# Expert outputs scattered into four regions in two interleaved chains, with the shared expert computed at the change-over

### What does this kernel compute?

```python
# 1. linear attention, 32 heads of 64, with a decay per head, RMS norm, sigmoid gate
x = layernorm(x + (sigmoid(x @ gate_w.T) * rmsnorm(attn)) @ out_w.T)
# 2. mixture of experts: 64 experts of inner width 96, 6 per token
scores = sigmoid(x @ gate_w);  topk_ids = grouped_topk(scores + bias);  w = normalised * 2.5
y      = sum over the 6 experts of  w_e * ((silu(x @ Wg_e) * (x @ Wu_e)) @ Wd_e)   # at most 48 tokens per expert
shared = (silu(x @ ws_gate) * (x @ ws_up)) @ ws_down
out = layernorm(x + y + shared)
```

### Which lines change?

The sums get four regions (expert number modulo 4), and scatters form two chains: pair p waits only for pair p - 2. Regions 2 and 3 start as zeros; region 1 starts as `x1`, stored per sequence, and region 0 as the shared expert's rows. The shared expert is computed in 16 units, one per sequence, at the change-over: `x1` split into two float16 halves is stored per sequence and loaded again, three float16 products make gate and up, and the rows go straight to region 0. The pair loop is written out without hardware loops, its index columns are used in place, and the ring of expert weights has 16 places instead of 8. The end reads four regions per chunk; ScalarE issues the stores of the output.

```diff
+REGIONS = 4
-RING = 8
+RING = 16
+XRING = 8
...
+            def store_x1(b):
+                sp.wait_ge(s_x1, b)
+                sp.dma_start(x1_t[bass.ds(b - 1, 1)].rearrange("o p t n -> (o p) t n"), xr[:, :, 0:HID]).then_inc(s_x1r, 16)
+            def store_split(b):
+                sp.wait_ge(s_x1l, b)
+                sp.dma_start(x1_split[bass.ds(b - 1, 1)].rearrange("o p n -> (o p) n"),
+                             x1hl[:, :, :, :].rearrange("p w c n -> p (w c n)")).then_inc(s_x1s, 16)
...
+TAIL = ["g0 g1", "d0 g2 d1 g3 d2 g4 d3", "", "d4", "g5 g6 d5 g7 d6 d7", "", "g8 g9 d8 g10 d9 g11 d10", "",
+        "d11 g12 g13 d12 d13 g14 g15 d14 d15"]
...
+            def unit_gate_up(j):
...
+                for s in range(2):
+                    last = group(pGU[j % 2][0:FF, s * T:(s + 1) * T],
+                                 [((wshh, wshl)[w][:, c, s * FF:(s + 1) * FF], units[j][:, t, c, :])
+                                  for c in range(NC) for w, t in PASSES])
+                last.then_inc(s_ugu, 1)
+            def unit_down(j):
+                pe.wait_ge(s_ush, j + 1)
+                wait(pe, s_uev, j - 1)
+                for t in range(NT):
+                    last = group(pUD[j % 2][:, t * HID:(t + 1) * HID], [(us[0:FF, j % 2, t * P:(t + 1) * P], wsd[:, :])])
+                last.then_inc(s_udn, 1)
...
+            def unit_store(j):
+                act.wait_ge(s_udn, j + 1)
+                wait(act, s_ust[j % UEV], 16 * (j // UEV))
+                nc.scalar.activation(ue[j % UEV], pUD[j % 2][:, :], ACT.Copy).then_inc(s_uev, 1)
+                act.wait_ge(s_uev, j + 1)
+                act.dma_start(shared_t[j], ue[j % UEV].rearrange("p (t n) -> p t n", t=NT)).then_inc(s_ust[j % UEV], 16)
...
             def transpose_tokens(p, r):
-                for c in range(NC):
-                    nc.tensor.transpose(pT[r % 2][:, SH + c * P:SH + (c + 1) * P], x1s[:, r, c * P:(c + 1) * P], ident[:, :])
...
             def gate_up(p, r):
-                for s in range(2):
-                    last = group(pH[r % 2][0:FF, SH + s * P:SH + (s + 1) * P],
-                                 [(wsh[:, c, s * FF:(s + 1) * FF], sxT[:, r % 2, c, :]) for c in range(NC)])
...
             def down(p, r):
-                nc.tensor.matmul(pDn[r % 2][:, SH:SH + HID], sh[:, r % OUTBUF, :], wsd[:, :], start=True, stop=True)
...
-                    wait_apart(pool, s_pool_passed, (s_wo, p + 1), (s_sc, 16 * p))
-                    nc.gpsimd.indirect_dma_start(sums[:, :], bass.IndirectOffsetOnAxis(ap=scol[:, r:r + 1], axis=0),
-                                                 wo[:, r % OUTBUF, :], None, compute_op=ALU.add).then_inc(s_sc, 16)
+            def scatter(p):
+                pool.wait_ge(s_wo, p + 1)
+                wait(pool, s_sc[p % 2], 16 * (p // 2))
+                nc.gpsimd.indirect_dma_start(sums[:, :], bass.IndirectOffsetOnAxis(ap=sidx[:, p:p + 1], axis=0),
+                                             wo[:, p % OUTBUF, :], None, compute_op=ALU.add).then_inc(s_sc[p % 2], 16)
...
-            for c in range(FINALS):
-                sp.dma_start(f0[c], parts[0][c]).then_inc(s_fl[c], 16)
-                sp.dma_start(f1[c], parts[1][c]).then_inc(s_fl[c], 16)
+            regions = sums[0:REGIONS * TOK, :].rearrange("(r c p k) n -> c p r k n", r=REGIONS, p=P, k=FIN)
+            for lane in range(2):
+                sp.wait_ge(s_sc[lane], 16 * (PAIRS // 2))
             for c in range(FINALS):
+                sp.dma_start(fin[c], regions[c]).then_inc(s_fl[c], 16)
```

More of the change, by code:

```diff
@@ L228, in block_kernel @@
[L228 to L237, removed]
+        late = 2 * in_w * PAIR_W
+        units = [xe[:, j, :] for j in range(UNIT_EARLY)]
+        units += [W[:, late + j * 2 * NC * T:late + (j + 1) * 2 * NC * T] for j in range(SEQS - 1 - UNIT_EARLY)]
+        units = [u.rearrange("p (w c n) -> p w c n", w=2, c=NC) for u in units] + [x1hl[:, :, :, :]]
@@ L239, in block_kernel @@
+        us, uu = q32, k32
+        ue = [xh[:, :].bitcast(F32), xl[:, :].bitcast(F32), gt[0][:, :], gt[1][:, :]]
+        CHUNK = REGIONS * FIN * HID
+        fin = []
+        for area, words in ((W32, NQ * (QW + GW)), (D1, NQ * QH * T), (Wo32, NQ * OW), (flat, 2 * PREP)):
+            fin += [area[:, i * CHUNK:(i + 1) * CHUNK].rearrange("p (r k n) -> p r k n", r=REGIONS, k=FIN)
+                    for i in range(words // CHUNK)]
+        assert len(fin) >= FINALS
         pA, pB, pC, pO = [ctx.enter_context(nc.psum_tensor(n, [P, 512], F32)) for n in ("pA", "pB", "pC", "pO")]
@@ L278, in block_kernel @@
         s_mask, s_w = sem("s_mask"), sem("s_w")
-        s_tile = [sem(f"s_tile{i}") for i in range(RING)]
-        s_sho = sem("s_sho")
+        s_wshh, s_wshl = sem("s_wshh"), sem("s_wshl")
+        s_x1h, s_x1l = sem("s_x1h"), sem("s_x1l")
+        s_x1s = sem("s_x1s")
+        s_x1r = sem("s_x1r")
+        s_un = [sem(f"s_un{i}") for i in range(2)]
+        s_ugu, s_uact, s_ush = sem("s_ugu"), sem("s_uact"), sem("s_ush")
+        s_udn, s_uev = sem("s_udn"), sem("s_uev")
+        s_ust = [sem(f"s_ust{i}") for i in range(UEV)]
         s_cum, s_cume = sem("s_cum"), sem("s_cume")
@@ L286, in block_kernel @@
         s_slots = sem("s_slots")
-        s_gcol = sem("s_gcol")
         s_ring = [sem(f"s_ring{i}") for i in range(RING)]
-        s_gath = [sem(f"s_gath{i}") for i in range(RING)]
+        s_gath = [sem(f"s_gath{i}") for i in range(XRING)]
         s_mT, s_xgT = sem("s_mT"), sem("s_xgT")
@@ L293, in block_kernel @@
         s_md, s_wo = sem("s_md"), sem("s_wo")
-        s_sc = sem("s_sc")
+        s_sc = [sem(f"s_sc{i}") for i in range(2)]
         s_fl = [sem(f"s_fl{i}") for i in range(FINALS)]
+        s_fp = sem("s_fp")
         s_fadd, s_fst, s_fag = sem("s_fadd"), sem("s_fst"), sem("s_fag")
@@ L386, in _ @@
+            for j in range(UNIT_EARLY):
+                load_unit(j)
             sp.wait_ge(s_g, STEPS)
-            for r in range(in_d, RING):
+            for j in range(UNIT_EARLY, SEQS - 1):
+                load_unit(j)
+            for r in range(in_w):
                 load_pair(r, r)
-            sp.wait_ge(s_rows, 16 * SEQS)
-            for r in range(RING):
-                load_tile(r, r)
             sp.wait_ge(s_Sm, 2 * STEPS)
-            for r in range(in_d):
+            for r in range(in_w, in_w + in_d):
@@ L394, in _ @@
                 load_pair(r, r)
+            sp.wait_ge(s_D, STEPS)
+            for r in range(in_w + in_d, RING):
+                load_pair(r, r)
+            store_x1(SEQS)
             store_rows(SEQS)
[L396 to L403, removed]
@@ L406, in _ @@
-            parts = [a.rearrange("(c k p) n -> c p k n", p=P, k=FIN) for a in (sums[0:TOK, :], sums[TOK:2 * TOK, :], out)]
-            sp.wait_ge(s_sc, 16 * PAIRS)
-            sp.wait_ge(s_sho, TOK // P)
-            for c in range(FINALS):
-                sp.dma_start(f0[c], parts[0][c]).then_inc(s_fl[c], 16)
-                sp.dma_start(f1[c], parts[1][c]).then_inc(s_fl[c], 16)
-            for c in range(FINALS):
-                sp.wait_ge(s_fo, c + 1)
-                sp.dma_start(parts[2][c], fo[c]).then_inc(s_out, 16)
+            for p in range(RING, PAIRS):
+                sp.wait_ge(s_md, p - RING + 1)
+                load_pair(p, p % RING)
@@ L545, in piece, with unit @@
                     nc.tensor.matmul(pC[0:EXP, P:T], mask[:, 1, :], triu[:, 0:P], start=False, stop=True).then_inc(s_cum, 1)
+            def unit_gate_up(j):
+                if j == 0:
+                    pe.wait_ge(s_wshl, 1)
+                    pe.wait_ge(s_ve, STEPS)
+                if j == 1:
+                    pe.wait_ge(s_Sm, 2 * STEPS - 1)
+                if j < SEQS - 1:
+                    pe.wait_ge(s_un[j >= UNIT_EARLY], 16 * (UNIT_EARLY if j < UNIT_EARLY else SEQS - 1 - UNIT_EARLY))
+                else:
+                    pe.wait_ge(s_x1l, SEQS)
+                wait(pe, s_uact, j - 1)
+                for s in range(2):
[9 more added lines that the diff above has]
+                last.then_inc(s_udn, 1)
+            def unit(u):
+                (unit_gate_up if u[0] == "g" else unit_down)(int(u[1:]))
             def bank_of_attention(b, q):
@@ L554, in step @@
                 g = b * NQ + q
-                if isinstance(b, int) and b == SEQS and q >= 2:
+                tail = isinstance(b, int) and b == SEQS
+                if tail and q >= 2:
                     piece(b, q, STEPS)
+                    if q == 2:
+                        unit_down(4)
+                    if q == 3:
+                        for u in "g5 g6 d5 g7 d6 d7".split():
+                            unit(u)
+                    if q == 5:
+                        for u in "g8 g9 d8 g10 d9 g11 d10".split():
+                            unit(u)
                     return
@@ L565, in step @@
                     attention((q - 2) % NQ, g - 2)
+                if tail:
+                    for u in ("g0 g1", "d0 g2")[q].split():
```

(153 more changed lines are left out.)

139 lines of the change are left out of this document (87 added, 52 removed).

### What does the profiler show before the change?

The page is one execution under the profiler, slowest core; times in us unless marked ns, Lnnn a source line. Parts: engine busy times, 40 slices in busy tenths (PEclk is TensorE's granted clock), DMA queues, the critical chain, the costliest instruction groups (busy, mean ns, idle before and its releaser), DMA issues. The chain is left out here.

```text
span 1478.0 us, 36820 instructions
## 1 busy us (share of the span) xinstructions
PE 1350.9 (91%) x13960; PEld 1101.8 (75%) x13960; DVE 899.4 (61%) x2586; ACT 653.6 (44%) x1289; POOL 344.8 (23%) x406
## 2 busy tenths in 40 slices
PE   7999999999999999999999999999999993887820
PEld 5888888888888888888888888888888872554510
DVE  7757575666665656666666666666656574333328
ACT  8644444444444444444444444444444440222204
POOL 0222222122221212121212121212121211444422
PEclk9999999999999999999999999999999995889865
DMA  8810000000000000000000000000000024667538
GB/s 329 308 42 2 23 0 23 0 23 0 23 0 23 0 23 0 23 0 23 0 23 0 23 0 23 0 23 0 23 0 23 0 61 121 173 177 190 132 80 284
DMA packets 57153, 82.09 MB, mean 56 GB/s; under 512 B 4800, under 2 KB 46368, under 8 KB 56224
## 3 DMA queue, kind: packets, MB, share of 16 engines
q1 hardware_dynamic: 51488, 73.42, 15.5%
q0 software_dynamic: 5632, 8.26, 3.1%
HBM read 60.03 MB, written 21.63 MB: 55 GB/s over the span
## 5 line engine op out<-in xcount | busy, mean ns | idle before, releaser
L423 PE MATMUL pB<-sb_xh,sb_W 128*128 (+1 forms) x2048 | 350.4, 273 | 0.6 <-ACT sb_kh L688 0.5
L1109 POOL TENSOR_TENSOR sb_fold<-sb_sq 128x256 f32<-128x256 f32 x128 | 111.7, 873 | 902.7 <-ACT sb_sq L707 902.7
L423 PE MATMUL pB<-sb_xl,sb_W 128*128 (+1 forms) x1024 | 279.7, 273 | 0.0
L423 PEld LDWEIGHTS pB<-sb_xh,sb_W 128*128 128x128 f16 x2048 | 200.6, 98 | 24.8 <-DVE sb_W L794 0.8
L705 ACT ACTIVATE sb_yh<-sb_y 128x512 f16<-128x512 f32 x128 | 80.7, 630 | 289.3 <-DVE sb_y L810 289.3
L499 PE MATMUL pC<-sb_S,sb_v 128*64 128x256 f32 (+1 forms) x2048 | 195.0, 333 | 0.0
L818 DVE TENSOR_TENSOR sb_ql<-sb_q,sb_qh 128x512 f16<-128x512 f32 x128 | 88.0, 688 | 168.6 <-ACT sb_qh L681 165.2
L513 PE MATMUL pO<-sb_Wo,sb_yh 128*128 128x256 f16 x1024 | 176.8, 275 | 5.5 <-DVE sb_yl L814 5.5
L423 PE MATMUL pA<-sb_xh,sb_W 128*128 (+1 forms) x1024 | 175.9, 274 | 5.6 <-DVE sb_W L794 5.6
L680 ACT ACTIVATE sb_q<-pA 128x512 f32<-128x512 f32 x128 | 76.5, 597 | 231.7 <-PE pA L423 231.7
L423 PE MATMUL pA<-sb_W,sb_xh 128*128 128x256 f16 x1024 | 175.9, 274 | 1.7 <-ACT sb_qh L681 1.7
(11 more groups left out here) (166 smaller groups left out, 2276.7 us busy)
## 6 DMA issues: line engine op xcount, KB each, us to landing
sb_D<-w_experts SPq DMA_DIRECT2D x24, 384.0 KB, 3.7
sb_stage<-wprep SPq DMA_DIRECT2D x7, 1280.0 KB, 6.5
sums<-sb_zeros SPq DMA_DIRECT2D x2, 4096.0 KB, 24.0
gather_rows<-sb_xr SPq DMA_DIRECT2D x16, 320.0 KB, 2.3
sb_D<-w_down SPq DMA_DIRECT2D x24, 192.0 KB, 4.3
sb_xs<-xT SPq DMA_DIRECT2D x17, 256.0 KB, 2.8
sb_D<-decay SPq DMA_DIRECT2D x8, 512.0 KB, 7.6
sb_xn<-x SPq DMA_DIRECT2D x16, 256.0 KB, 2.9
```

The source lines that it names most:

```text
L423: last = nc.tensor.matmul(dst, a, m, start=(i == 0), stop=(i == len(terms) - 1), **kw)
L1109: nc.gpsimd.tensor_tensor(fold[:, :], sq[:, 0:T], sq[:, T:2 * T], ALU.add).then_inc(s_fold, 1)
```

### How long did it take before?

| | |
|---|---|
| median of 3 runs | 1482.69 us |
| profiled execution, its own time | 1479.91 us |
| its span in the profile | 1478.0 us |
| mean granted TensorE clock | 0.954 of full speed |
| TensorE busy | 1350.9 us in 13,960 records (0.097 us per record) |
| VectorE, ScalarE, GpSimd busy | 899.4, 653.6, 344.8 us |
| last token rows of the attention stored | about 1251 us |
| first and last scatter issued | 1271.7 and 1429.3 us |
| first read of the sums, end of the span | 1432.9 and 1478.0 us |

### What was predicted before the run?

The prediction took each scatter's wait for the one before as the bound, with TensorE close and GpSimd's 3.03 us per pair as floor. Terms: -55 + 10 + 20 + 3 = -22 us, so 1460 us, between 1434 and 1482.

### What happened to the run time?

The kernel now needs 2.3% less time.

The changed kernel took 1448.18 us, the median of 4 runs (1445.23 to 1451.28), against 1482.88 us for the kernel before beside it. The ratio is 0.9773, with a 95% interval of 0.9749 to 0.9798. The profiled execution has a span of 1446.1 us, 31.9 us less than before.

| stretch | before, us | after, us | difference |
|---|---|---|---|
| start to the first scatter's issue | 1271.7 | 1276.0 | +4.3 |
| first to last scatter's issue | 157.6 | 101.9 | -55.7 |
| last scatter's issue to the end | 48.7 | 68.2 | +19.5 |

The account below looks back on a forecast made before the run.

Parts of the forecast that it names:

- its largest term: Pair loop: two scatters under way and no shared expert cut a step from 5.08 to 3.3 us, gaining 55 us.
- the change-over and the attention: Before the pair loop: queueing ahead of the routing chain costs about 10 us, added stores and element-wise instructions about 3 us.
- The pair loop: 31 steps between scatters: 3.3 us each instead of 5.08, above GpSimd's own 3.03 us per pair; 55 us gained.
- The final part: The end after the last scatter: four regions read instead of two, transfers setting the pace at 353 GB/s; 20 us lost.
- The way to the other side: Pair loop stays at 4.2 us per pair, change-over loses 25 us: about 1504 us; chance of slower 0.11.

### Why the prediction had its largest term right, and which of its steps failed

The kernel went from 1482.88 to 1448.18 us, 34.7 us faster, where 22 us were forecast (1460 us, between 1434 and 1482); in the profiled executions it is 31.9 us. Of the 9.9 us between 22 and 31.9, 8.7 us come from one term, that of the change-over and the attention.

**The main cause.** The kernel became faster because two scatters may be under way at a time. Each scatter had waited for the landing of the one before, so that a pair took 5.08 us; with two interleaved chains it takes 3.29 us, and 31 steps give 55.7 us. With the two chains turned back into one and all else of the change left in place, the step went to 4.73 us and the kernel took 1491.37 us, slower than before. With the two chains alone put into the kernel before, the step was 3.42 us. The chains are enough for the gain in the loop; the move of the shared expert is not needed for it. As that run reads only two of the four regions at the end, its time of 1435.83 us isn't that of a complete kernel; with the 19.3 us added by which its final part is shorter, an estimate is 1455 us, against 1448.18 us for the whole change. It includes 8.7 us by which that kernel, zeroing all four regions, stores the last token rows later.

The prediction named this cause, but the timeline that it read it from does not show it. It read the wait of 2.07 us ahead of a scatter as the wait for the scatter before, and the row names VectorE's weighing as what ended it. Over the whole old loop 35.5 us in 15 waits were put down to the landing, and 31.1 us in 10 waits to VectorE. That the chain set the pace is shown by the two runs, not by that timeline.

**The pair loop: size right, floor wrong.** The prediction put a step at 3.3 us and the gain at 55 us; measured were 3.29 us and 55.7 us. It named GpSimd's own work, 3.03 us, as the floor and added some time for a near TensorE and the loads of expert weights. The binding limit was TensorE: its records fill 80.00 of 80 us in the changed loop, at a granted clock of 0.50, where it had been 0.87. Ten added matmuls per pair brought the clock to 0.99 and the step down to 3.02 us, which is GpSimd's floor. The prediction had counted the shared expert's leaving as relief for TensorE and had kept the clock out of the term; the lower clock ate that relief, since 3.42 us with the shared expert in the loop and 3.29 us without it are nearly the same. That the size came out is partly luck: about half the work at half the clock.

The Trainium skill, on the page "TensorE: Matmul & The Clock Gate" (section "Part 1: The HAM clock gate (the "warmup" mystery)"), says that "the default state is throttled, and activity releases the throttle". The trace agrees in the direction, 0.50 without and 0.99 with the added matmuls; it also shows a stretch of 80 us without a gap between the records at 0.50, and there the measurement decides. The page "Perfetto Trace Analysis" (section "Identifying the Most-Contended Engine") warns against reading matmul busy time as the distance to the peak. This case agrees: what filled 80.00 of 80 us at 0.50 took, together with the ten added matmuls per pair and for more pairs, 73.56 us at 0.99.

**The change-over and the attention: the term was too large.** The prediction charged 10 us for the units (the sixteen pieces of the shared expert's work) that queue in front of the routing chain, and 3 us for stores and instructions added to the attention. The first scatter came 4.3 us later. The last token rows were issued at 1251.7 us against 1251.5 us, so that the attention and the routing together lost 0.2 us. The units fill idle time, and they keep TensorE's clock at 1.00 where it had fallen to 0.5; with all units left out the first scatter came only 1.5 us earlier, which is within what such profiles differ by. The prediction had no term for what did cost time: the last token rows took 10.09 us to land, and the first gather started 7.5 us later than before. They were issued behind sixteen pairs of expert weights on the same queue, and from 1240 to 1260 us the transfers ran at 361 GB/s, where it had been 35 GB/s. With the units left out the landing still took 7.99 us, so the units are not its cause; that the weights are is argued, as no run held them back.

**The final part: size right partly by luck, mechanism half right.** The prediction charged 20 us and measured were 19.5 us, for four regions read instead of two. Two of its figures were off. Its rate of 353 GB/s came from a stretch in which VectorE was busy for 20.00 of 20 us, so it was not what the transfers could do; they ran at about 400 GB/s, at which the 21.0 MB take 52 us and not 60. And the 45 us of the old end run from the first read of the sums, not from the last scatter, which was issued 48.7 us before the end. Counted from the first read, the part grew from 45.1 to 64.5 us, so that about 12 us and not 6 came on top of the transfers. The prediction said that transfers would set the pace. They do run at about 400 GB/s for most of that part, but once the first chunks are in, no engine waits for a landing: VectorE's and GpSimd's sums, which slow one another, take 3.31 us per chunk. With GpSimd's sum left out VectorE waited for landings, and 65.6 us remained of the 68.2 us from the last scatter's issue to the end. Both limits lie within 4% of one another. That only relief on both would give the time back follows from this, and was not tried.

**The way to the other side.** The prediction feared a loop at 4.2 us per pair, with TensorE at a lower clock. The clock did fall, to 0.50 from the old loop's 0.87, but TensorE's work per pair had fallen with it.

### What carries over to other kernels?

When a read-modify-write to memory waits for the one before, look at how many independent targets the updates could have: a second chain gave 44.7 us here for one changed wait, and its price, the reading of more regions at the end, was forecast as bytes over the rate of the old final part. Look first at what set that rate: here it was VectorE's, and the forecast came out because two errors cancelled. When work is taken from TensorE, read its busy time together with the granted clock: less work at a lower clock can take the same time. Work put into idle stretches of TensorE may be nearly free and even keep the clock up, but look at what is queued ahead of a short transfer on the critical path: here it took 10.09 us to land.

### What did the runs show of the hardware that was not expected?

- A row of TensorE records without a gap went with the lower of the two clocks. The changed pair loop ran for 80 us without a gap between them at a granted clock of 0.50. In the same loop with ten float16 matmuls (128 x 128 on 256 columns) added per pair it was 0.99, and in the kernel before with two chains, where the shared expert's float32 matmuls are still in the loop, 1.00.
- VectorE's and GpSimd's two-input instructions hold one another up. VectorE's sum of 128 x 512 elements took 0.67 us when it started ahead of GpSimd's, which then took 1.69 us; started 0.17 us behind, it took 1.63 us and GpSimd's 1.26 us. The Trainium skill, on the page "SBUF — State Buffer" (section "Who interferes with whom"), says that a `tensor_tensor` with both inputs in SBUF contends with GpSimd's reads, and states: "Issue order, not op shape, decides who blocks." The trace agrees: in both orders the instruction that started second was the one that took longer, and with GpSimd ahead VectorE's sum ended at 1429.06 us, 0.54 us after GpSimd's end at 1428.52 us.
- The same store of token rows landed late beside full queues: it took 10.09 us behind 16 pairs of weights, with transfers at 361 GB/s around it. Before, at 35 GB/s, the first gather had started 3.8 us after its issue (1251.5 to 1255.3 us).
